# A new software-pipeline order, new offsets and a new PSUM bank layout for a chunked delta-rule attention kernel

### What does this kernel compute?

```python
def _short_conv(x, w):                       # k = 4 taps, then silu
    xp = jnp.pad(x, ((0, 0), (k - 1, 0), (0, 0)))
    return jax.nn.silu(sum(xp[:, j:j + x.shape[1], :] * w[:, j] for j in range(k)))
q = _short_conv(h @ wq, conv_q); k = _short_conv(h @ wk, conv_k); v = _short_conv(h @ wv, conv_v)
g = -jnp.exp(A_log)[:, None] * jax.nn.softplus(h @ f_a @ f_b + dt_bias)
beta = jax.nn.sigmoid(h @ b_w)
q, k = _l2norm(q) * scale, _l2norm(k)        # 32 heads of 128
def step(St, inp):                           # over the tokens of a sequence
    qt, kt, vt, gt, bt = inp
    St = St * jnp.exp(gt)[..., None]
    err = jnp.einsum('bhk,bhkv->bhv', kt, St)
    St = St + bt[..., None, None] * kt[..., None] * (vt - err)[..., None, :]
    ot = jnp.einsum('bhk,bhkv->bhv', qt, St)
    return (St, ot)
og = o * jax.nn.sigmoid(h @ g_a @ g_b)
o = og * jax.lax.rsqrt(jnp.mean(og * og, axis=-1, keepdims=True) + EPS) * onorm_w
x = x + o @ wo                               # then a gated ffn, then a second block's ffn
```

### What does the change do?

The order of operations in `step` is written anew on TensorE, ScalarE, GpSimd and VectorE, with the waits that go with it. Some operations move across the boundary of a step, so their offset changes by one (`level(1, i + 3)` at the end of a step becomes `level(1, i + 2)` at the head of the next). The bank table is new. Seven events are dropped and others take their place. Every operation, its operands' shapes and their number stay as they were. The load of the key weights moves ahead of the other loads of a step.

```diff
-            BK = {"G": (0, 0), "K0": (4, 4), "K1": (5, 5), "K2": (5, 5), "K3": (5, 5), "L0": (2, 2), "L1": (1, 1), "L2": (2,
-                  2), "L3": (4, 4), "L4": (4, 4), "L5": (0, 0), "L6": (3, 3), "O": (4, 4), "S0": (5, 5), "S1":
+            BK = {"G": (0, 0), "K0": (4, 4), "K1": (2, 2), "K2": (0, 0), "K3": (4, 4), "L0": (5, 5), "L1": (2, 2), "L2": (2,
+                  2), "L3": (4, 4), "L4": (5, 5), "L5": (4, 4), "L6": (3, 3), "O": (2, 2), "S0": (2, 2), "S1":
...
@@ TensorE, around the late part of a step
                         if on(i + 4):
                             after(eng, "accq", i + 4)
                             after(eng, "lev6", i + 2)
+                            after(eng, "qev6", i + 2)
                             project(1, 0, i + 4)
-                        if full(i + 3):
-                            after(eng, "vtc", i + 3)
-                            diagonal(i + 3)
+                        if on(i + 2):
+                            after(eng, "zc5", i + 2)
+                            after(eng, "uc3", i + 1)
+                            y_product(5, i + 2)
                         if on(i + 3):
                             after(eng, "qkk", i + 3)
+                            after(eng, "qkq", i + 3)
                             after(eng, "ktc", i + 2)
-                            after(eng, "qkq", i + 3)
                             level(0, i + 3)
-                        if on(i + 2): y_product(5, i + 2)
-                        if on(i + 4): project(1, 1, i + 4)
-                        if on(i + 3):
-                            after(eng, "gq0", i + 3)
-                            after(eng, "kodd", i + 3)
-                            after(eng, "kb0", i + 3)
-                            level(1, i + 3)
...
+                        if full(i + 3): diagonal(i + 3)
@@ TensorE, the new head of a step
+                        if on(i + 3): project(1, 1, i + 3)
+                        if on(i + 2):
+                            after(eng, "kb0", i + 2)
+                            after(eng, "gq0", i + 2)
+                            after(eng, "kodd", i + 2)
+                            level(1, i + 2)
+                        if on(i + 1):
+                            after(eng, "dcp", i + 2)
+                            after(eng, "y5pc", i + 1)
+                            z_product(6, i + 1)
+                        if on(i + 1):
+                            after(eng, "gq6", i + 1)
+                            errors(0, i + 1)
...
+                        if on(i + 2):
+                            after(eng, "tr0", i + 2)
+                            z_product(1, i + 2)
@@ VectorE, the end of a step
-                        if on(i + 2): grow_queries(6, i + 2)
-                        if full(i + 1):
-                            after(eng, "o3", i + 1)
-                            gate_out(i + 1)
-                        if full(i + 3): start_queries(i + 3)
...
                         if full(i + 3):
-                            after(eng, "diag", i + 3)
-                            take_diagonal(i + 3)
-                        if on(i + 3):
-                            after(eng, "dm", i + 3)
+                            after(eng, "o3", i + 1)
+                            start_queries(i + 3)
+                        if full(i + 1):
+                            after(eng, "o3", i + 1)
+                            gate_out(i + 1)
+                        if on(i + 3):
                             after(eng, "lvl0", i + 3)
-                            take_level(0, i + 3)
-                        if on(i + 3): grow_queries(0, i + 3)
+                            grow_queries(0, i + 3)
@@ VectorE, the new head of a step
+                        if full(i + 2):
+                            after(eng, "diag", i + 2)
+                            take_diagonal(i + 2)
+                        if on(i + 2):
+                            after(eng, "dm", i + 2)
+                            take_level(0, i + 2)
...
+                        if on(i + 1): grow_queries(6, i + 1)
+                        if on(i + 2):
+                            after(eng, "lev0", i + 2)
+                            start_inverse(i + 2)
```

More of the change, by code:

```diff
@@ L779, in step @@
                     def step(i):
+                        if on(i + 3): project(1, 1, i + 3)
[11 more added lines that the diff above has]
+                            errors(0, i + 1)
+                        if full(i):
+                            after(eng, "zqa", i)
+                            after(eng, "y5c", i + 1)
+                            out_sums(i)
+                        if on(i + 2):
+                            after(eng, "tr0", i + 2)
+                            z_product(1, i + 2)
+                        if on(i + 1):
+                            after(eng, "zc6", i + 1)
+                            y_product(6, i + 1)
+                        if on(i + 2):
+                            after(eng, "gq1", i + 2)
+                            after(eng, "gk1", i + 2)
+                            after(eng, "zc1", i + 2)
+                            level(2, i + 2)
+                        if on(i + 2): y_product(1, i + 2)
+                        if on(i + 1):
+                            after(eng, "rc0", i + 1)
+                            after(eng, "y6c", i + 1)
+                            solve(0, i + 1)
                         if on(i + 4):
@@ L799, in step @@
                             state(0, i + 1)
-                        if has_q(i + 4): project(0, 1, i + 4)
+                        if on(i + 2):
+                            after(eng, "tanh", i + 1)
+                            after(eng, "tr1", i + 2)
+                            z_product(2, i + 2)
                         if on(i + 2):
@@ L810, in step @@
                             errors(1, i + 1)
[L811 to L815, removed]
+                        if full(i):
+                            after(eng, "nout", i)
+                            out_product(0, i)
+                        if on(i + 4):
+                            after(eng, "lev3", i + 2)
+                            project_z(i + 4)
                         if on(i + 1):
@@ L818, in step @@
                             solve(1, i + 1)
-                        if full(i):
-                            after(eng, "nout", i)
-                            out_product(0, i)
+                        if on(i + 2):
+                            after(eng, "tr2", i + 2)
+                            z_product(3, i + 2)
                         if on(i + 4): project(2, 1, i + 4)
@@ L849, in step @@
                             solve(2, i + 1)
+                        if full(i): out_product(1, i)
                         if on(i + 2):
@@ L853, in step @@
                         if on(i): state(3, i)
-                        if full(i + 1): output(1, i + 1)
                         if on(i + 1):
+                            after(eng, "lev5", i + 2)
                             after(eng, "uc2", i + 1)
+                            after(eng, "qev5", i + 2)
                             state(2, i + 1)
                         if on(i + 2):
-                            after(eng, "up4", i + 2)
+                            after(eng, "gq5", i + 2)
                             after(eng, "gk5", i + 2)
                             level(6, i + 2)
-                        if full(i + 1): output(2, i + 1)
+                        if on(i + 2):
+                            after(eng, "tr4", i + 2)
+                            z_product(5, i + 2)
                         if on(i + 1):
@@ L865, in step @@
                             errors(3, i + 1)
[L866 to L869, removed]
+                        if full(i + 1): output(0, i + 1)
                         if on(i + 2):
@@ L872, in step @@
                             turn_keys(i + 2)
+                        if full(i + 1): output(1, i + 1)
                         if on(i + 1):
+                            after(eng, "zc5", i + 2)
                             after(eng, "rc3", i + 1)
                             solve(3, i + 1)
-                        if full(i): out_product(1, i)
+                        if on(i + 3):
+                            after(eng, "zp", i + 4)
+                            turn_values(i + 3)
+                        if full(i + 1): output(2, i + 1)
                         if full(i + 1):
@@ L903, in step @@
[L903 to L913, removed]
@@ L1050, in step @@
                     def step(i):
+                        if on(i + 2): copy_odd_keys(i + 2)
+                        if on(i + 2):
+                            after(eng, "vtr", i + 2)
+                            take_values(i + 2)
+                        if on(i + 3):
+                            table(LN_EXP)
+                            after(eng, "rnd", i + 3)
+                            softplus_log(i + 3)
+                        if full(i):
```

(163 more changed lines are left out.)

209 lines of the change are left out of this document (50 added, 159 removed), and 10 rows, old and new, of the table BK.

### What does the profiler show before the change?

The page is one execution under the profiler, slowest core; times in us unless marked ns, Lnnn a source line. Parts: engine busy times, 40 slices in busy tenths (PEclk is TensorE's granted clock), DMA queues, the critical chain, the costliest instruction groups (busy, mean ns, idle before and its releaser), DMA issues. The chain is left out here.

```text
span 3094.5 us, 169089 instructions; the slowest of 8 cores (3040.8 to 3094.5 us)
## 1 busy us (share of the span) xinstructions
PE 2917.2 (94%) x75668; PEld 2053.0 (66%) x75668; DVE 2451.2 (79%) x6053; ACT 2072.1 (67%) x4855; POOL 1792.6 (58%) x2906
## 2 busy tenths in 40 slices
PE   6899999999999999999999999999999999999988
PEld 4466666666666666666666766766666666666657
DVE  3688888888778777788878777889999999999832
ACT  3577677767766666667766666777777767776632
POOL 1366666666666656566656566666666666666510
PEclk9899999999999989999999989999999999999889
DMA  5001100000000000000000000011110100100000
GB/s 105 18 26 42 34 21 21 22 20 21 19 18 21 19 18 19 21 23 26 26 26 25 26 23 26 28 27 29 29 27 27 28 27 27 29 27 26 10 3 7
DMA packets 144321, 78.60 MB, mean 25 GB/s; under 512 B 27872, under 2 KB 142560, under 8 KB 143600
## 3 DMA queue, kind: packets, MB, share of 16 engines
q1 hardware_dynamic: 143040, 65.64, 7.9%
q0 software_dynamic: 560, 2.16, 0.3%
HBM read 67.24 MB, written 0.52 MB: 22 GB/s over the span
## 5 line engine op out<-in xcount | busy, mean ns | idle before, releaser
L1220 POOL TENSOR_TENSOR KB<-KB,tot 128x256 f32<-128x256 f32 x768 | 535.8, 698 | 974.3 <-PE bank L696 473.7
L643 PE MATMUL bank<-hn,w_qkv 128*128 128x512 f32 (+1 forms) x1280 | 649.2, 589 | 7.3 <-PEq L56 4.2
L1303 DVE SCALAR_TENSOR_TENSOR acc<-bank,HP,acc 128x511 f32<-128x511 f32 (+2 forms) x864 | 635.6, 736 | 3.9 <-ACT hnew L944 3.7
L1354 DVE TENSOR_TENSOR QKF<-QKF,tot 128x256 f32<-128x256 f32 (+1 forms) x768 | 530.8, 691 | 4.1
L696 PEld LDWEIGHTS bank<-QKF,KB 128*32 128x32 f32 x16384 | 181.7, 112 | 269.9 <-DVE QKF L1354 195.9
L937 ACT ACT_TABLE_LOAD x261 | 334.9, 1283 | 7.2 <-PEq L56 3.4
L717 PEld LDWEIGHTS bank<-inv,Am 32*32 32x32 f32 x16384 | 184.0, 108 | 180.2 <-DVE inv L1362 96.3
L1035 ACT ACTIVATE U<-bank,nD 128x128 f32<-128x128 f32 x512 | 187.5, 366 | 172.1 <-PE bank L752 171.6
L1213 POOL TENSOR_TENSOR tot<-tot 128x128 f32<-128x128 f32 (+4 forms) x640 | 281.9, 441 | 10.0
L740 PE MATMUL bank<-invT,Zm 32*32 32x16 f32 x16384 | 240.2, 181 | 36.2 <-issue 35.6
L696 PE MATMUL bank<-QKF,KB 128*32 128x16 f32 (+1 forms) x16384 | 234.8, 189 | 21.5 <-issue 5.2
(11 more groups left out here) (221 smaller groups left out, 6485.4 us busy)
## 6 DMA issues: line engine op xcount, KB each, us to landing
w_qkv<-in_L_attn_wk_dram SPq DMA_DIRECT2D x128, 128.0 KB, 2.2
w_qkv<-in_L_attn_wv_dram SPq DMA_DIRECT2D x128, 128.0 KB, 2.3
w_fb<-in_L_attn_f_b_dram SPq DMA_DIRECT2D x128, 64.0 KB, 1.9
w_qkv<-in_L_attn_wq_dram SPq DMA_DIRECT2D x64, 128.0 KB, 2.3
w_o<-in_L_attn_wo_dram SPq DMA_DIRECT2D x32, 128.0 KB, 2.1
w_s<-in_L_ffn_W_dram SPq DMA_DIRECT2D x3, 1024.0 KB, 11.6
w_s<-in_L_attn_w_dram SPq DMA_DIRECT2D x24, 128.0 KB, 3.3
xs<-in_L_attn_x_dram POOLq DMA_DIRECT2D x1, 2048.0 KB, 17.9
```

The costliest lines, as they stand in the source:

```text
L643: mm = eng.matmul(bk("p" + "qkv"[n_], t)[:, first:], w_qkv[t % 2][:, n_, k, :], hn[:, k, tok], start=(k == 0), stop=(k == KD - 1))
L1220: eng.tensor_tensor(e_, e_, t_.to_broadcast([P, GROUP // (2 * m), m]), ALU.mult).then_inc(ev[f"gk{s}"], 1)
L1303: tell(eng.scalar_tensor_tensor(dst, bk("p" + x_, t)[:, 0:GROUP - sh], w_, dst, ALU.mult, ALU.add), f"{x_}t{j}")
L1354: tell(eng.tensor_tensor(o_, o_, t_.unsqueeze(1).to_broadcast([P, nf, GROUP // (2 * m), m]), ALU.mult), f"gq{s}")
```

### What were the times without the change?

| | value |
|---|---|
| measured time, median of 3 | 3075.32 us |
| the profiled execution's own time | 3096.44 us |
| its span, core 2, the slowest of 8 (3040.8 to 3094.5 us) | 3094.5 us |
| TensorE (PE) busy | 2917.2 us, 94% |
| VectorE (DVE) busy | 2451.2 us, 79% |
| ScalarE (ACT) busy | 2072.1 us, 67% |
| GpSimd (POOL) busy | 1792.6 us, 58% |
| mean granted TensorE clock, cores | 0.959 to 0.972 |

### What was predicted before the run?

The prediction took TensorE to bound the kernel where the change acts. It summed 3075 us, less 10 at level 0 of full tiles, plus 5 in short tiles, to 3070 us, range 3035 to 3108.

### Did it help?

Run time went up by 1.4%.

The changed kernel is slower: ratio 1.014 to the kernel before, 95% interval 1.009 to 1.019. The ratio compares undisturbed runs, 3118.42 to 3127.44 us against 3074.98 to 3089.68 us; the medians of all runs, 3165.82 and 3082.5 us, also hold runs in which one die was slowed. The profiled execution took 3127.44 us, where that of before took 3096.44 us; the mean span of its eight cores is 3102.1 us, where it was 3067.9. (Eight events were dropped by the change and eight added, not seven dropped, as the description of the change has it.)

A forecast was written before the change was run, and what follows sets the result against it.

The forecast's parts named there:

- That TensorE bounds the kernel: Where the change acts, TensorE sets the time: its busy row is 94% of the span.
- That only its idle time can change: Every engine's work stays and TensorE's order is almost the old one, so only TensorE's idle time can be removed or added.
- The gain of 10 us at level 0 of the full tiles: Level 0's products wait 0.31 us per full tile for VectorE's query start, 10.1 us over 31 tiles; 10 us taken off.
- The chain level 0, key growth, level 1 in short tiles: Less TensorE work between level 0 and level 1 adds 0 to 0.15 us in each of 96 tiles, likeliest 5 us.
- New waits elsewhere: The first small product now sits behind a VectorE chain too; another nothing to 20 us allowed.
- The clock was left as it is: The clock falls in places, to 0.83 between 1020 and 1040 us, without a wait the change addresses; that loss stays.

### Why was the prediction wrong?

The forecast was 3070 us, no change; the measured ratio is 1.014 (1.009 to 1.019), about 43 us on the 3075 us of before. The main cause is the order itself: work that TensorE waits for stands later than before in the queue of VectorE and, by the trace alone, in that of GpSimd. At an equal count of TensorE instructions in a short tile, the means of the cores stand 19.4 us apart (1154 instructions, the changed kernel against the old order with one wait more) and 31.9 us (1152 instructions, both orders with waits left out), and most of it is idle time of TensorE, 14.9 and 25.4 us. A second, smaller cause is the count of TensorE's instructions, which the change raised by one in each short tile. They arrive in blocks of 256, and TensorE stands idle at a block's end when the next block is late; the count decides where in a tile the block ends fall. Alone, in the old order, it made the profiled execution 14.8 us longer in the mean of the cores, with a ratio of 1.003 (0.998 to 1.008).

The steps that failed are the sum's terms: 10 us taken off at level 0, nothing added for waits elsewhere, and the clock's loss left as it is. Point by point:

- **That TensorE bounds the kernel** held: it is busy 94% in both pages, so small waits count. **That only its idle time can change**, because its work stays, failed. The matmuls are the same 75668, but TensorE is busy 2921.4 us with them in the mean of the cores, where it was 2900.0. That is 21.4 of the 34.2 us between the two profiled executions; idle time is the other 12.8.
- **The gain of 10 us at level 0 of the full tiles** failed. The wait was 0.31 us and became 0.38 us. The step took the query start to be held by what stands directly around it, the gating of the output. It is held by VectorE's queue: the change put the softplus low part (0.95 us) ahead of it as well, and this was in the diff. With that operation moved back as well as the last growth of keys and queries the wait was gone; with the growth alone moved it had stayed at 0.38 us.
- **The chain level 0, key growth, level 1 in short tiles**, 0 to 0.15 us, held: level 1 starts 1.14 us after the start of the half projection between them, where it was 1.21 us.
- **New waits elsewhere** were allowed for with nothing to 20 us, only behind that chain, and put into the sum with none of it. This failed; two lay elsewhere. In each full tile the errors product waits 0.31 us for the last growth; with this growth moved to the head of VectorE's step, a full tile took 26.88 us instead of 27.21, where the old order has 26.82. So the new 0.31 us here and the 0.07 us more at level 0 account for the 0.39 us that a full tile is longer, some 10 us in tiles 100 to 127. In short tiles level 4 waits 0.36 us for a key growth on GpSimd (18.5 us over 52 tiles, against none in the old order); a short tile at the full clock is longer by 0.11 to 0.22 us in all. That this growth is the reason is argued from the trace and not tested.
- **The kernel before had its own losses in the full tiles, which hid this one.** Without late blocks its full tile takes 26.82 us, but their mean is 27.15, against 27.22 after. With one wait left out the old order keeps nearly all of them at 26.8. So the two traces side by side show 1.7 us for tiles 100 to 127, and the pair with 1152 instructions shows 13.3 us. Of these about 10.5 are 27 times the 0.39 us; the rest is late blocks, as this pair differs by one instruction in the full tiles (1278 and 1279).
- **The clock was left as it is**, because no wait that the change touched was seen at its falls. This failed. Between 240 and 740 us on core 1 the granted clock was 0.98 before and 0.95 after, and at the entry into the full tiles 1.00 and 0.95. (Its levels are 1.2 and 2.4 GHz; these are means over a stretch.) Of the 251 falls in tiles 4 to 95 of the changed kernel, all cores, 62% had TensorE standing idle for over 0.5 us shortly ahead of them, against 13% of moments taken at random at full clock; before it was 61% of 180 falls, against 15%. Such gaps are mostly those in the middle of a burst of small products. With 1152 instructions in a short tile there are 100 falls in the old order and 118 in the new. So the falls go with the gaps; what brought on the remaining four in ten is not shown.
- **The burst gaps themselves were taken for missing records or left unnamed** ("issue"). They are late instruction blocks. Leaving out one wait in each step of the old order, 1153 to 1152 instructions in a short tile, took idle time at block ends from 63.2 to 24.2 us a core and the kernel to a ratio of 0.978 (0.970 to 0.986). The Trainium skill ("Advanced Engine Details and Errata", ISA Cache) gives a line of 256 instructions, and the gaps stand at multiples of 256 from each other, as it says.

The rival causes were tried. One instruction more in each step of the old order, as the change has it in a short tile, moves the tiles that late blocks slow down from between 32 and 64 to between 8 and 32; with its ratio of 1.003 it cannot be the whole 1.4%. The moved load of the key weights, put back, left the ratio at 1.014 (1.004 to 1.023).

Of the 31.9 us between the orders at 1152 instructions, 13.3 lie in tiles 100 to 127 and 7.1 in the entry, tiles 96 to 100; tiles 0 to 8 have 4.7 and tiles 8 to 96 have 9.0, and the start and the end give 2.5 back. The entry and the first tiles have not been taken apart. Nor is it shown why the tiles that late blocks slow down are slower by 0.7 to 1.7 us in the changed kernel than in the one before at the same place of the block ends.

### What carries over to other kernels?

On an engine that is busy 94 to 98% of the time, walk each wait of the new order back through the whole queue of the engine that releases it: here it was an operation two places ahead, and not the neighbour, that decided. Where idle time shows inside a burst that carries no wait, number the engine's instructions: if the gaps stand at multiples of 256, the count of instructions in one pass of the loop is a tuning parameter, and one covered wait more or less can weigh more than the reordering. Compare two orders at the same count, in every stage of the kernel, or the one effect hides the other. And compare the bottleneck's busy time as well as its idle time: the same work took 21.4 us longer at a lower clock.

### What did the runs show that was not expected?

- TensorE stood idle 63.2 us a core at block ends before, and 24.2 us with a single wait fewer in each step: 2.2% of the kernel for one instruction in 1153. Of the 65.0 us in the mean of the cores 31.0 are busy time (2900.0 to 2869.0 us), as the mean clock rose from 0.965 to 0.973.
- A block's transfer took about 0.9 to 1.4 us, and in most gaps TensorE went on 2.2 to 2.9 us after its start. A burst of 32 small matmuls and their 32 weight loads passes in 0.37 us, so two such bursts use up half a block, 128 instructions, in 0.74 us.
- The same place of a block end costs differently in two orders: 21.49 us before and 23.17 us after, for tiles whose start lies 0.25 to 0.31 into a block.
- Moving the softplus low part back took away a wait of 0.38 us on TensorE and brought one of about 1.0 us behind it, 16 times in 650 us, with VectorE busy 575 of them (88%).
